# Unweighted graph stages: all 49 tiles swept with float32r products of converted counts, no gathers

## The diff under test

Stages 0 to 4 sweep all 49 tiles densely. The features are split into a high and a low float32r part (one tensor of high and low halves in stage 2), and each count block, loaded as bfloat16, is converted to float32r by ScalarE or VectorE before TensorE multiplies it. Gathers, row splits and row tables of these stages go away; the counts cover the whole graph, in four lists instead of three; the weight scatters run paced by the units of stages 1 to 4. The posts are ordered by unit of the sweep. Stages 5 to 13 keep their split.

```diff
-SPLITS = [FIRST, SECOND] + [EARLY] * 3 + [LATE] * 9
-CUTS = [0, 3, 7, len(EARLY.dense)]
+WHOLE = Split([], [4] * 11 + [3, 2])
+SPLITS = [WHOLE] * STAGES + [LATE] * (STG - STAGES)
+CUTS = [0, 2, 7, 11, len(WHOLE.dense)]
-         for i, (chunk0, chunk1) in enumerate(((132, 347), (334, 619), (607, CHUNKS)))]
+         for i, (chunk0, chunk1) in enumerate(((0, 143), (130, 483), (469, 755), (741, CHUNKS)))]
 LISTS.append(Lanes(265, CHUNKS, LATE.ns * P, N))
+CONVERTED = 4
+RAW = 4
+def by_vector(a, k, u):
+    if a == 2:
+        return u % 2 == 1
+    if k == PASSED - 1:
+        return False
+    return u in ((9, 11) if k == 0 else (1, 3, 5, 7))
+SUMS, TURN, MIX, HIDE = 1, 3, 5, 5
 # SyncE
-                sp.wait_ge(lanes_ready, NC)
+                sp.wait_ge(lanes_ready, NC + 1)
...
+                            if n >= RAW:
+                                wait_converted(sp, n - RAW)
+                            to = raw[n % RAW][:, 0:nb * w * P].rearrange("p (b n) -> p b n", b=nb)
+                            sp.dma_start(to, of[:, first:first + nb, 0:w * P]).then_inc(raw_in[n % RAW], 16)
 # GpSimd
-                for a, p in enumerate(SPLITS):
+                for i in range(LISTS[NC].lane):
+                    pool.wait_ge(unit_used, UNIT0[1] + i)
+                    scatter(NC, i)
+                for a in range(STAGES, STG):
 # ScalarE (VectorE has the same with tensor_copy)
+            def converts(n):
+                act.wait_ge(raw_in[n % RAW], (n // RAW + 1) * 16)
+                if n >= CONVERTED:
+                    act.wait_ge(unit_used, n - CONVERTED + 1)
+                cols = unit_columns(n)
+                act.activation(converted[n % CONVERTED][:, 0:cols], raw[n % RAW][:, 0:cols], ACT.Copy).then_inc(scalar_converted, 1)
 # TensorE
+            def swept(n):
+                a, k, u = n // (PASSED * PASSED), n // PASSED % PASSED, n % PASSED
...
+                if u == 0 and at >= 2:
+                    pe.wait_ge(z_done, at - 1)
+                if k == 0 and a:
+                    pe.wait_ge(x_rdy, GROUP0[a - 1] + u + 1)
+                wait_converted(pe, n)
+                for o in range(nb):
+                    for i, part in enumerate(parts_of(a)):
+                        last = u == PASSED - 1 and o == nb - 1 and i == len(parts_of(a)) - 1
+                        ins = pe.matmul(bank[:, 0:w * P], part[:, first + o, :], converted[n % CONVERTED][:, o * w * P:(o + 1) * w * P],
+                                        start=u == 0 and o == 0 and i == 0, stop=last and not own)
+                if u == PASSED - 1 and own:
+                    ins = selves(a, bank, WHOLE.starts[k], w)
+                ins.then_inc(unit_used, 1)
 # VectorE
-            def split_up(to, x, rest=None):
+            def split_up(high, low, x):
+                rest = rest_of[:, 0:x.shape[1], 0:x.shape[2]]
+                then(V.tensor_single_scalar(rest.bitcast(I32), x.bitcast(I32), -4096, ALU.bitwise_and))
+                V.tensor_copy(high, rest)
+                return V.tensor_tensor(low, x, rest, ALU.subtract)
+            def passed_at(a, u):
+                settles = {0: MIX + 1, 1: 13, 2: HIDE + 3, 3: TURN + 1}[a]
+                return max(unit_turn(a, PASSED - 1, u) + 1, unit_turn(a, u, PASSED - 1) + settles)
```

More of the change, by code:

```diff
@@ L8 @@
 BF16 = mybir.dt.bfloat16
+F32R = mybir.dt.float32r
 ALU = mybir.AluOpType
@@ L132, in __init__ @@
         self.width = NEAR + self.lane + NEAR + 1
-        assert NEAR < self.lane <= self.edge0
-LISTS = [Lanes(chunk0, chunk1, (EARLY.ns + 4 * CUTS[i]) * P, min((EARLY.ns + 4 * CUTS[i + 1]) * P, N))
-         for i, (chunk0, chunk1) in enumerate(((132, 347), (334, 619), (607, CHUNKS)))]
+        assert NEAR < self.lane and (not chunk0 or self.lane <= self.edge0)
+LISTS = [Lanes(chunk0, chunk1, 4 * CUTS[i] * P, min(4 * CUTS[i + 1] * P, N))
+         for i, (chunk0, chunk1) in enumerate(((0, 143), (130, 483), (469, 755), (741, CHUNKS)))]
 LISTS.append(Lanes(265, CHUNKS, LATE.ns * P, N))
@@ L167, with ending @@
 AHEAD_UNITS = 6
+CONVERTED = 4
+RAW = 4
+PASSED = len(WHOLE.dense)
+def by_vector(a, k, u):
[4 more added lines that the diff above has]
+    return u in ((9, 11) if k == 0 else (1, 3, 5, 7))
+BY_VECTOR = [by_vector(a, k, u) for a in range(STAGES) for k in range(PASSED) for u in range(PASSED)]
+VECTOR_BY = [0] + list(itertools.accumulate(BY_VECTOR))
+SCALAR_BY = [n - v for n, v in enumerate(VECTOR_BY)]
+SUMS, TURN, MIX, HIDE = 1, 3, 5, 5
+def ending(n):
+    return [divmod(n, PASSED * PASSED)[0:1] + (n // PASSED % PASSED,)] if 0 <= n < UNIT0[STAGES] and n % PASSED == PASSED - 1 else []
 def pace(a, c):
@@ L178, in turning @@
 def turning(beat):
-    return [(a, r) for a in range(STG) if 0 <= beat - BEAT0[a] < 2 * SPLITS[a].beats
+    return [(a, r) for a in range(STAGES, STG) if 0 <= beat - BEAT0[a] < 2 * SPLITS[a].beats
             for r in range(SPLITS[a].ng) if BEAT0[a] + SPLITS[a].turns[r] == beat]
@@ L191, in xo_turn @@
 def xo_turn(a, r):
-    return sum(SPLITS[i].ng for i in (0, 1, 2, 3, 4, 7, 10) if i < a) + r
+    return sum(SPLITS[i].ng for i in (4, 7, 10) if i < a) + r
 def turns_back(kind):
@@ L232, in program @@
         xres = sb("xres", [P, TILES, D])
-        hcur = sb("hcur", [P, TILES, D])
+        hcur = nc.alloc_sbuf_tensor_at("hcur", [P, TILES, D], F32, offset=x_at)
+        x_high = nc.alloc_sbuf_tensor_at("x_high", [P, TILES, D], F32R, offset=x_at)
+        x_low = nc.alloc_sbuf_tensor_at("x_low", [P, TILES, D], F32R, offset=room_at)
+        converted = [nc.alloc_sbuf_tensor_at(f"converted{i}", [P, UNIT * 512], F32R, offset=at) for i, at in enumerate(
+            [room_at + x_bytes + i * UNIT * 2048 for i in range(CONVERTED - 1)] + [ring_at])]
+        raw = [nc.alloc_sbuf_tensor_at(f"raw{i}", [P, UNIT * 512], BF16, offset=at) for i, at in enumerate(
+            [ring_at + UNIT * 2048 + i * UNIT * 1024 for i in range(2)] + [hot_at + i * UNIT * 1024 for i in range(2)])]
+        assert x_bytes + 3 * UNIT * 2048 <= room_bytes and UNIT * 4096 <= ring_bytes and UNIT * 2048 <= (SPAN - 4) * P * 4
         outacc = xres
@@ L278, in program @@
         small = SLOTS * UNIT * 256
-        rflat = sb("room", [P, small + TILES * D])[:, :]
+        rflat = nc.alloc_sbuf_tensor_at("room", [P, small + TILES * D], F32, offset=room_at)[:, :]
         room = rflat[:, 0:SLOTS * UNIT * 512].rearrange("p (s n) -> p s n", s=SLOTS)
[L281 to L285, removed]
         ring = rflat[:, 0:RING * D].rearrange("p (r d) -> p r d", d=D)
@@ L407, in program @@
         unit_in = [sem(f"unit_in{i}") for i in range(SLOTS)]
+        raw_in = [sem(f"raw_in{i}") for i in range(RAW)]
+        vector_converted, scalar_converted = names("vector_converted scalar_converted")
         (unit_used, row_high_in, row_parts_in, batch_done, x_rdy, rows_out, z_done, f_zt_ps, f_zt_done, f_h_ps, f_h_done,
@@ L477, in parts_of, with wait_converted, unit_columns @@
         def parts_of(a):
[L479 to L489, removed]
+            return [x_high] if a == 2 else [x_high, x_low]
+        def wait_converted(eng, n):
+            if BY_VECTOR[n]:
+                eng.wait_ge(vector_converted, VECTOR_BY[n + 1])
+            else:
+                eng.wait_ge(scalar_converted, SCALAR_BY[n + 1])
+        def unit_columns(n):
+            k, u = divmod(n % (PASSED * PASSED), PASSED)
+            return WHOLE.dense[k] * WHOLE.dense[u] * P
         def tiles_v(a):
@@ L567, in fast @@
                 lane_load(lanes[NC][6], A["edge_weight"], LISTS[NC])
-                sp.wait_ge(lanes_ready, NC)
[L569 to L574, removed]
+                sp.wait_ge(lanes_ready, NC + 1)
+                for a in range(STAGES):
+                    for k, w in enumerate(WHOLE.dense):
                         if a == 0 and k in CUTS:
                             sp.wait_ge(scattered[CUTS.index(k)], LISTS[CUTS.index(k)].lane * 16)
-                        of = m[k * P:(k + 1) * P, :].rearrange("p (b n) -> p b n", n=512)
+                        of = counts[k * P:(k + 1) * P, :].rearrange("p (b n) -> p b n", n=512)
+                        for u in range(PASSED):
+                            n = unit_turn(a, k, u)
+                            first, nb = WHOLE.order[u][2], WHOLE.order[u][3]
+                            if n >= RAW:
+                                wait_converted(sp, n - RAW)
+                            to = raw[n % RAW][:, 0:nb * w * P].rearrange("p (b n) -> p b n", b=nb)
+                            sp.dma_start(to, of[:, first:first + nb, 0:w * P]).then_inc(raw_in[n % RAW], 16)
+                sp.wait_ge(scattered[NC], LISTS[NC].lane * 16)
+                sp.wait_ge(unit_used, UNIT0[STAGES])
+                for a in range(STAGES, STG):
+                    for k, w in enumerate(SPLITS[a].dense):
+                        of = weights[k * P:(k + 1) * P, :].rearrange("p (b n) -> p b n", n=512)
                         for u in range(FROM[a].ng):
```

(213 more changed lines are left out.)

119 lines of the change are left out of this document (40 added, 79 removed).

## What the kernel has to compute

```python
agg = segment_sum(h[src], dst)                 # stages 0, 1 (SAGE): agg / deg, then two products
agg = segment_sum(h[src] * norm[:, None], dst) # stages 2, 3, 4 (GCN): norm = dinv[src] * dinv[dst]; stage 2 has 64 features
x = segment_sum(w[:, None] * x[src], dst)      # stages 5..13 (three layers of three hops): w = dinv*edge_attr*dinv
x = layernorm(x + block(x))                    # after each block
```

## Where the time went without the edit

| what | value |
|---|---|
| median of 3 runs | 6741.1 us (6738.74 to 6741.11) |
| the profiled execution | 6742.86 us, span 6740.6 us, mean granted clock 0.958 |
| busy: PE / PEld / DVE / ACT / POOL | 5489.1 / 2922.1 / 3536.9 / 1309.6 / 4647.8 us |
| chain that ended last, by engine | PE 53%, POOL 19%, DVE 12%, issue 9%, DMA 5% |
| same chain, by line | sweep with float32 (L1157) 37%, count scatters (L652) 11%, sweep with bfloat16 (L1153) 9% |
| gathered products (L1187) | 9936 weight loads of about 99 ns |
| DMA, mean over the span | 260 GB/s; 308 to 310 GB/s at 0.88 to 0.89 busy in late slices |

### Profiler output for the unedited kernel

How to read it: one execution, slowest core, us unless ns; L and a number is a source line. 1 busy time by engine, 2 the same in 40 slices (tenths; PEclk the granted TensorE clock), 3 DMA queues, 4 the chain that set the end, 5 groups by cost and what they waited for, 6 DMA issues and landing times.

```text
span 6740.6 us, 83924 instructions
## 1 busy us (share of the span) xinstructions
PE 5489.1 (81%) x29669; PEld 2922.1 (43%) x29670; DVE 3536.9 (52%) x9923; ACT 1309.6 (19%) x3688; POOL 4647.8 (69%) x4671
## 2 busy tenths in 40 slices
PE   0010560979888999989999999999999999999998
PEld 0010230544544454445544545455454455545444
DVE  8970800534454343435555475554646655455576
ACT  0000000101111000113233232332322323233222
POOL 4787777777756777777577575766757657577664
PEclk9999785999999999999999999999999999999999
DMA  9776340656677666778889898888988888889876
GB/s 363 286 305 243 89 142 2 196 169 186 187 230 221 205 204 212 229 254 315 300 309 320 305 322 300 294 307 310 322 304 311 308 295 308 303 320 309 319 285 220
DMA packets 657251, 1754.15 MB, mean 260 GB/s; under 512 B 131674, under 2 KB 406675, under 8 KB 554392
## 3 DMA queue, kind: packets, MB, share of 16 engines
q1 hardware_dynamic: 401066, 1408.82, 59.6%
q0 software_dynamic: 148368, 218.90, 10.8%
q10 hardware_dynamic: 107388, 120.98, 5.2%
HBM read 1513.28 MB, written 236.26 MB: 260 GB/s over the span
## 4 chain that ended last, share of the span: by engine, by line
PE 53%; POOL 19%; DVE 12%; issue 9%; DMA 5%; ACT 2%; ACTq 0%; POOLq 0%; SPq 0%; DVEq 0%
PE pwide L1157 37%; POOL counts L652 11%; PE pwide L1153 9%; POOL ring_f L695 4%; DMA ring_f<-table,f_src 4%; POOL weights L652 4%; PE pstep L1187 3%; PE pwide L1246 1%; DVE hot L1734 1%; DVE ring_f L1729 1%; DVE room L1348 1%; DVE lane_val L1353 1%; DVE ring_f L1733 1%; DVE stats L1853 1%; DVE zz L1756 1%
## 5 line engine op out<-in xcount | busy, mean ns | idle before, releaser
L695 POOL DMA_INDIRECT ring_f<-table,f_src x3168 | 3097.3, 978 | 1509.7 <-issue 786.6
L1157 PE MATMUL pwide<-room,acc 128*128 128x512 f32 (+2 forms) x4410 | 1887.7, 572 | 27.5 <-DMA room<-weights 27.5
L1157 PE MATMUL pwide<-room,hcur 128*128 128x512 f32 (+2 forms) x3528 | 1499.9, 569 | 0.0
L1729 DVE SCALAR_TENSOR_TENSOR ring_f<-ring_f,f_wgt 128x128 f32<-128x128 f32 x2592 | 759.1, 347 | 1104.4 <-ACT ring_f L796 1100.4
L796 ACT ACTIVATE ring_f<-ring_f,f_wgt 128x128 bf16<-128x128 f32 x2592 | 884.1, 393 | 1748.8 <-DMA ring_f<-table,f_src 952.5
L1157 PEld LDWEIGHTS pwide<-room,acc 128*128 128x128 f32 x4410 | 807.0, 193 | 713.3 <-issue 652.3
L652 POOL DMA_INDIRECT counts<-lane_val,lane_idx x725 | 812.8, 1121 | 326.0 <-issue 249.0
L1153 PE MATMUL pwide<-room,hcur 128*128 128x512 bf16 (+2 forms) x2695 | 819.9, 372 | 239.1 <-DMA room<-counts 239.1
L1153 PE MATMUL pwide<-room 128*128 128x512 bf16 (+2 forms) x2695 | 999.9, 372 | 0.0
L1157 PEld LDWEIGHTS pwide<-room,hcur 128*128 128x128 f32 x3528 | 640.8, 191 | 538.6 <-issue 489.6
L1187 PEld LDWEIGHTS pstep<-hot,ring_f 128*128 128x128 bf16 x6624 | 405.3, 99 | 684.4 <-issue 345.0
(11 more groups left out here) (340 smaller groups left out, 3342.6 us busy)
## 6 DMA issues: line engine op xcount, KB each, us to landing
room<-weights SPq DMA_DIRECT2D x693, 1024.0 KB
room<-counts SPq DMA_DIRECT2D x495, 512.0 KB
room<-weights SPq DMA_DIRECT2D x162, 768.0 KB
weights<-zz SPq DMA_DIRECT2D x63, 1792.0 KB
room<-weights SPq DMA_DIRECT2D x162, 512.0 KB
counts<-zz ACTq DMA_DIRECT2D x44, 1568.0 KB, 8.5
ring_f<-table,f_src POOLq DMA_INDIRECT x3168
room<-counts SPq DMA_DIRECT2D x100, 384.0 KB
```

The lines of the kernel that those rows point to most:

```text
L695: pool.indirect_dma_start(out=ring_f[:, slot, :], out_offset=None, in_=rows_from[:, :], in_offset=bass.IndirectOffsetOnAxis(ap=f_src[:, c: ...
L1157: ins = pe.matmul(bank[:, 0:w * P], x_of(a)[:, first + o, :], room[:, n % SLOTS, o * w * P:(o + 1) * w * P], start=begins, stop=ends)
L1729: ins = V.scalar_tensor_tensor(rows_[:, i, :], rows_[:, i, :], f_wgt[:, batch * HB + i:batch * HB + i + 1], high[:, i, :], ALU.mult, ALU.s ...
```

## A guess before measuring

The prediction took TensorE to bound stages 1 to 4 and GpSimd's count scatters to end stage 0. Its terms, 6741 - 457 + 95 + 60 + 80, gave 6519 us; it predicted 6520 us, range 6370 to 6730.

## Timing with the edit

New time over old: 2.5676, so slower.

The changed kernel takes 17308.6 us (median of 4 runs, 17306.98 to 17312.33) against 6741.1 us: ratio 2.5676, 95% interval 2.5632 to 2.5721. The forecast was 6520 us.

What follows compares the result with a forecast made beforehand.

Steps and rivals of the forecast that it cites:

- 49 x 49 blocks: Unweighted stages 1 to 4: 259 us a stage with two products, 130 with one; 907 us in all, 457 less.
- the strongest way to slower: Stages 1 to 4: float32r product at 0.46 us, products 1932 us instead of 907, about 7450 us total; chance of slower 0.20.
- A float32r product costs as much as a bfloat16 one.: TensorE, stages 1 to 4: a float32r product of 512 columns also takes 0.216 us, a price found in no row.
- Stage 0 loses 80 us to 148 more scatters.: Stage 0, GpSimd: 148 more scatters of about 1.4 us, first list dry sooner, against 144 gathers no longer following: +80 us.
- Stage 2 is bound by its loads, 225 us.: Stage 2: loading 78.7 MB of counts at 350 GB/s takes about 225 us, against 130 us of products: +95 us.
- Conversion costs ScalarE 1.4 us and VectorE 2.1 us a unit, and waiting on it 60 us.: Sweeps: estimated conversion times per unit of 2048 columns; both fit, but stand among the posts with three units of lead: +60.
- The sum: Whole kernel: 6741 less 457 for products, plus 95 for DMA, 60 for conversion and 80 for stage 0, giving 6519 us.

## Afterwards

### Why the prediction was wrong

The main cause of 17308.6 us is not in the sweeps at all. The kernel has two programs, one with sweeps and a general one that gathers all edges, and a test of the edge list chooses. The change reuses the name `MIX` for an offset of 5 where the test reads it as 16; an upper bound of 2432 edges becomes 1024, which lies under the lower bound of 1920 beside it, the input's 2122 to 2261 edges exceed it, and every engine takes the general program: 11648 gathers at 1.37 us each, 15951 us. With the offset under another name (and the discard addresses of the scatters spread wider) the same change takes 6531.8 us; the kernel before with the line `MIX = 5` added takes 17262.0 us; the renamed kernel, wider spread included, with only that one bound lowered to 1024 takes 17328.2 us, so the spread isn't what decides.

**The step that failed** is one that the prediction took without a word. It priced "49 x 49 blocks" of sweeps as the work of stages 1 to 4, and so assumed that the sweep program still runs. The constant's new value stood in the diff, and no term of the sum asked who else reads it. The rival that it named as the strongest way to slower, a float32r product at half the float32 price (7450 us), was on the same assumption, so that no part of the range reached the outcome.

**The terms, seen where the sweeps do run** (offset renamed, span 6524.5 against 6740.6 us, 216 less):

- *A float32r product costs as much as a bfloat16 one.* Nearly: 0.227 against 0.216 us for 512 columns, 5% more, which over the forecast 907 us of products is 46 us (an estimate). The rival of half the float32 price, 0.46 us, is excluded.
- *Stage 0 loses 80 us to 148 more scatters.* The direction was right, the size too small. The first line is the scatters of the renamed kernel, with first and last start, the second its weight scatters, which start when stage 0's last unit is used; the third is the kernel before, whose tile `acc` holds the high parts of stage 1:

```profile
L689 POOL DMA_INDIRECT counts<-lane_val,lane_idx x873: 952/958/2878, 73.7 to 1428.3; - x175
L689 POOL DMA_INDIRECT weights<-lane_val,lane_idx x567: 952/959/2148, 1472.4 to 2530.9; - x189
...
L1153 PE MATMUL pwide<-room,acc x2156: 272/379/634, 1357.4 to 2541.5; 128*128 128x512 bf16 x162, 128*128 128x384 bf16 x18, 128*128 128x256 bf16 x16
```

The last count scatter starts 257 us later than the 1171 of before, but there the gathers and products of stage 0 went on long after it. Stage 1's first product moves from 1357.4 to 1472.4 us, 115 later. The prediction let stages 1 to 4 begin at about 1450, where TensorE's part of the chain begins; by then the kernel before had done 217 of stage 1's 1617 products.

- *Stage 2 is bound by its loads, 225 us.* The mechanism held in part, the size was off: it lasts about 313 us, from 1799 to 2112. Part of the chain in that stretch (start us, us, what), and the busy times of a stretch around it (TensorE, weight loads, VectorE, ScalarE, GpSimd, then granted clock, DMA share, GB/s):

```profile
1869.29 0.97 DVE converted L1814
1870.28 3.65 DMA raw<-counts
...
1873.95 1.92 ACT converted L849
1875.89 3.64 DMA raw<-counts
...
1879.97 1.40 issue
1881.37 0.92 ACT zz L886 x4
...
1883.39 2.84 PE pwide L1163 x8
```

```profile
1790.00:2130.00 340.00, 245.25 (x1078) 192.37 (x1077) 182.70 (x417) 201.02 (x198) 210.76 (x185) 0.87 0.76 253
```

A raw slot (one of four buffers for blocks as loaded) is filled again only after its conversion, so a load of 3.65 us, a conversion of 1.92 and the next load stand in one line, and now and then a post on ScalarE stands between them. The DMA engines are busy for 0.76 of the stretch at 253 GB/s, not for all of it at 350 as assumed. The granted clock is 0.87 there, where it is 1.00 in stage 1; what that costs was not separated, and what a fifth slot would give was not tried.

- *Conversion costs ScalarE 1.4 us and VectorE 2.1 us a unit, and waiting on it 60 us.* The sizes were the wrong way round: 1913 ns on ScalarE and 1239 ns on VectorE for 2048 columns.

```profile
L849 ACT ACTIVATE converted<-raw 128x2048 fp32r<-128x2048 bf16 x386 | 731.4, 1913 | 1033.1 <-DMA raw<-counts 808.8 <-PE pwide L1163 220.8 <-PE pwide L1248 2.7
...
L1814 DVE CAST converted<-raw 128x2048 fp32r<-128x2048 bf16 x219 | 271.2, 1239 | 940.7 <-DMA raw<-counts 616.0 <-PE pwide L1163 309.6 <-PE pwide L1248 14.2
L849 ACT ACTIVATE converted<-raw 128x1024 fp32r<-128x1024 bf16 x105 | 109.3, 1056 | 46.0 <-PE pwide L1163 33.6 <-DMA raw<-counts 12.0 <-PE pwide L1248 0.3
...
L1814 DVE CAST converted<-raw 128x1536 fp32r<-128x1536 bf16 x36 | 34.8, 969 | 94.3 <-PE pwide L1163 47.3 <-DMA raw<-counts 44.5 <-PE pwide L1248 2.1
```

Two lengths of one operation give its price: (1913 - 1056) / 1024 = 0.84 ns a column on ScalarE and (1239 - 969) / 512 = 0.53 on VectorE, each beside a fixed part of about 0.2 us. The 2.1 us is what 382 ns for 384 columns gives when the fixed part is scaled too. The 1.4 us is what a line through ScalarE's 521 ns for 384 columns and 590 ns for 512 gives, but these are two operations, one reading `ring_f` and one the products in `pwide`. For converted blocks, the loads before them included, TensorE waited 75 us in stages 1 to 4, 57 of them in stage 2.

- *The sum.* From the first product of stage 1 to the first float32 product, stages 1 to 4 take 1587 us in the kernel before and 1261 in the renamed one, 326 less, where 302 less was forecast. The two stretches (us, TensorE's busy time first, then as above), before and renamed, and TensorE's longest wait in the first, its longest two in the second (us in total, times, longest):

```profile
1357.00:2944.00 1587.00, 1418.95 (x9049) 764.32 (x9047) 649.17 (x1858) 187.32 (x428) 1142.28 (x1152) 0.96 0.66 202
PE pstep L1187 <- DVE hot L1734: 120.4, 43, 23.3
...
1472.00:2734.00 1262.00, 1143.26 (x5597) 958.03 (x5598) 529.65 (x1233) 826.01 (x690) 658.54 (x567) 0.97 0.78 256
PE pwide L1163 <- DVE converted L1814: 59.5, 28, 7.2
PE pwide L1296 <- ACT zz L886: 28.6, 13, 4.0
```

TensorE is busy 276 us less and idle 49 less. Before, 120 of its idle 168 us were waits for gathered rows; they go with the gathers, and the sum had no term for them. The weighted stages take 3791 us against 3796. With +115, -326 and -5 that is the 216. The forecast sum of 6519 us lies 13 us under the 6531.8 of the renamed kernel partly by luck: it charged stage 0 35 us too little and saved 24 us too little in stages 1 to 4, which nearly cancels. It describes a program that the change as given never reaches.

### What to carry to other kernels

Where a kernel chooses between programs at run time, ask first of every change whether the choice can come out another way: follow each name that the diff assigns to all its readers, the tests of the data among them; an assertion that stands above the new binding doesn't see it. In a profile, count the operations that belong to one program alone before reading any stage; 11648 gathers and no sweep product settle here in one line what no sum of stage times can. Missing lines of stages that the diff leaves alone are the mark of another path, not of a slow stage.

### What was not expected of the hardware

The general program keeps TensorE at half its clock: the granted clock is 0.5 in nearly every slice (mean 0.525, the 1.2 GHz level) though TensorE counts as busy for 59% of the span, mostly in short groups between waits for gathers. The low clock does not go with the waits alone: from 400 to 1150 us TensorE counts as busy without a gap, on products one column wide, and the granted clock (third from the end) is 0.50 there too.

```profile
400.00:1150.00 750.00, 749.83 (x3515) 749.74 (x3515) 372.69 (x1752) 0.00 (x0) 0.00 (x0) 0.50 0.00 1
```

How much of the 17308.6 us hangs on the clock was not tried; TensorE has 14% of the chain, and GpSimd, issue and DMA have 79% together.

Weight loads of float32r take as long as those of float32. In the sweeps of the renamed kernel (duration ns min/median/max, first and last start us):

```profile
L1163 PEld LDWEIGHTS pwide<-converted,x_high x3185: 185/188/339, 855.8 to 2727.8; 128*128 128x128 f32 x200
```

```profile
L1240 PEld LDWEIGHTS pwide<-room,acc x4410: 187/191/338, 2733.5 to 6502.6; 128*128 128x128 f32 x192
```

```profile
L1153 PEld LDWEIGHTS pwide<-room,hcur 128*128 128x128 bf16 x2695 | 262.1, 100 | 495.6 <-issue 259.9
```

The first line is float32r (the trace names both it and float32 f32; the kernel's tiles tell them apart), the second float32, the third the bfloat16 loads of the kernel before, 100 ns in the mean. The float32r loads still overlap the products, as the next product starts 0.227 us after the last. The Trainium skill (TensorE: Matmul & The Clock Gate, Weight-path perf modes) gives the fast weight load to 128 weights of a type that is not FP32; the trace agrees for bfloat16 (100 ns) and float32 (191 ns), and shows float32r (188 ns) on the slow side.

VectorE converts 2048 bfloat16 columns to float32r in 1239 ns, 1.65 columns a ns, where the kernel before cast 384 columns from float32 to bfloat16 in 382 ns, 1.0 a ns. That gap is mostly the fixed part of an operation: by the price of its two lengths 384 columns would take 362 ns on VectorE and 520 on ScalarE (estimates from the 1536 and 2048 columns of the one, the 1024 and 2048 of the other), beside the 382 and 521 that the casts to bfloat16 took. A difference between the two conversions is not shown.
